# Bias by ScalarE and by 128-row matmuls, a first guess of 20 steps, and work moved across the ends of stages in a four-layer kernel

## The chip, the cores and the metric

The kernel runs on one core of a Trainium2 chip. The metric is the device time of one execution in microseconds (us). The engines are TensorE (PE in the profile; its weight loads are PEld), VectorE (DVE), ScalarE (ACT), GpSimd (POOL) and SyncE (SP), each with its own queue of instructions; SP and POOL start the DMA transfers here. Engines wait for one another by semaphores only.

## The reference

Four residual layers on x of 2 sequences × 2048 steps × 512 channels, with a condition vector c for each sequence:

```python
x = x + x * sigmoid(silu(c @ W1.T + b1) @ W2.T + b2)   # L0; its wavelet transform undoes itself
x = x + scan(tanh(x_t @ Wx + b + h @ Wh))              # L1, h starts as c
x = x + (shared_out + routed_out) / 4                  # L2: 2 shared experts, 8 routed, top 2
x = x + scan(tanh(h * (1 - alpha) + g * x_t))          # L3, g = sigmoid(h @ Wh.T + x_t @ Wz.T + b)
```

The first line gives what the reference's wavelet code amounts to, since all its bands are multiplied by the same gate. The router takes the best two of eight sigmoid scores for each of the 4096 tokens.

## The kernel before, in words

**Scans in parallel.** A scan of 2048 steps is cut into 32 segments of 64 steps for each sequence, so 64 *lanes* advance together, 64 steps long. Each lane needs the state at the end of the segment before it, which is not known. So a *first guess* runs the last steps of every segment from zero (24 in the RNN layer, the first 12 of them *rough*, with only the high f16 parts of the numbers; 28 in the leaky layer, behind another 28 rough ones that run inside the shared part before it), and then a *round* runs all 64 steps. After the round `e_diff`, the change of the states at the ends of the segments, is compared with 2^-19; only where it is larger does another round follow (`over_rounds`, L120). The profile shows one round in each layer.

**A step.** Four steps make a *chunk*. The input's share of the pre-activations of a whole chunk, 128x256 for each of four output blocks, is made in PSUM a chunk ahead, one block a step, by 12 fp32r matmuls (`bulk`, L263; 4 in a rough chunk), and one matmul of 2 rows adds the bias (L265: `b2`, the bias in two f16 parts, times `ones16`). The step's own 48 f16 matmuls (`state`, L279; 16 in a rough step) add the share of the state to 64 columns. ScalarE then does tanh twice, for the f16 high part `h_hi` (L381) and for the f32 `hist` (L383), VectorE the low part `h_lo` (L531); in the leaky layer ScalarE does the sigmoid (L372) and VectorE the products in between. Between these, ScalarE and VectorE split x of a later chunk into `x_hi` (L363) and `x_lo` (L432), and during the RNN's first guess VectorE also scales x by the gate, two quarters a step (L426).

**Start.** TensorE computes the gate of L0 (`gate_rows`, L221, and `gate_turns`, L226) behind a wait for all small inputs; meanwhile VectorE finds the scale of the recurrent weights (L473 to L484) and ScalarE brings them into f16 and fp32r (`wr_hi`, L345; `wx_hi`, L347).

**Stages.** After the RNN layer come the *first shared part* (both shared experts on half of the tokens, as 64 items; `first` L974, `second` L989; VectorE's `leave` L1347 adds a finished group of 512 tokens to x, `store_x` L845 writes it), the *routed* stage (L1593 to L1688: rows of tokens, gathered and sorted by expert, are transposed by DMA, run through their expert, and stored as y), the *second shared part* with the other half, which gathers y back by indirect DMA (L1552), and the leaky layer. Every stage is a block of its own, and every engine waits at its end for all others. Inside the first shared part the scales of the routed experts' weights are found: `spread_max` (L1021, L1023) sends two maxima over TensorE, and VectorE stands between and behind (`routed_scales`, L1244 to L1250). The rough steps inside the second shared part (`rough_step`, L1037 to L1043) have a bias matmul of 2 rows too (L1040).

The order on each engine is the order of the code; semaphore counts written out by hand hold the engines together.

## Time and profile before

| | |
|---|---|
| median of 3 runs | 2094.19 us (2093.47 to 2098.2) |
| profiled execution | 2095.79 us, of which its span is 2094.0 us |
| mean granted clock of TensorE | 0.986 |
| busy: TensorE, VectorE, ScalarE, GpSimd | 97%, 50%, 36%, 9% of the span |
| TensorE's largest waits | 11.1 us (first routed tile), 9.7 us (start) |

TensorE is busy in nearly every slice of the span, so a gain has to come out of its own row of matmuls or out of one of its gaps. The durations of overlapping matmuls add up to more than they cost, because one starts before the one ahead of it has ended; what a matmul costs is the distance between starts. The granted clock tells which of TensorE's two levels (1.2 and 2.4 GHz) held: 0.50 is the lower one throughout.

### The profile page before, as it was taken

To read this page: it belongs to the slowest core of one execution; us is meant where nothing else is said; L and a number is where in the kernel's file an instruction comes from. 1 tells how busy PE (TensorE), PEld (TensorE's weight loads), DVE (VectorE), ACT (ScalarE), POOL (GpSimd) and SP (SyncE) were. 2 spreads that over 40 slices of the span, in tenths; PEclk is the share of its full clock that TensorE was granted. 3 is DMA by queue.
4 is the path that set the end of the run, shared out by engine and by line. 5 is a ranking of instruction groups with operands and counts; after the bars stand their busy time and mean duration, and the time that the engine had idled before them with its cause. 6 is when DMAs were issued, how large, how long until landed. Compare 5 with 4: busy or idle time off the path is not lost. (4 is left out here: it accounts for less than half of the span.)

```text
span 2094.0 us, 45751 instructions
## 1 busy us (share of the span) xinstructions
PE 2025.0 (97%) x18404; PEld 1210.0 (58%) x18404; DVE 1049.7 (50%) x2186; ACT 750.2 (36%) x1584; POOL 198.7 (9%) x212
## 2 busy tenths in 40 slices
PE   7999979999999998999999989999999999999997
PEld 4999964444444443444444444444455555998886
DVE  4466646644774545111111156453653643677777
ACT  3333335423111333344444444211222222555554
POOL 0000000000065000211111121020110100000000
PEclk8999999999999999999999999999999999999999
DMA  7023326774353322999989865230230341001001
GB/s 283 3 102 120 120 87 199 218 183 137 125 181 102 141 101 94 243 202 206 204 199 206 177 210 181 76 131 11 85 103 16 97 146 71 3 3 42 40 40 44
DMA packets 250258, 258.05 MB, mean 123 GB/s; under 512 B 194312, under 2 KB 201614, under 8 KB 243440
## 3 DMA queue, kind: packets, MB, share of 16 engines
q1 hardware_dynamic: 237152, 220.27, 35.8%
q0 software_dynamic: 12944, 35.51, 6.2%
q8 instruction: 116, 1.90, 0.4%
q14 instruction: 46, 0.38, 0.1%
HBM read 153.67 MB, written 56.43 MB: 100 GB/s over the span
## 5 line engine op out<-in xcount | busy, mean ns | idle before, releaser
L974 PE MATMUL sh_p<-xh,arena 128*128 128x512 f16 x2048 | 612.1, 381 | 11.7 <-DVE xl L1224 7.5
L974 PE MATMUL sh_p<-xl,arena 128*128 128x512 f16 x1024 | 389.5, 380 | 0.0
L974 PEld LDWEIGHTS sh_p<-xh,arena 128*128 128x128 f16 x2048 | 200.9, 98 | 255.8 <-issue 14.6
L989 PE MATMUL sh_p<-sh_h_hi,arena 128*128 128x512 f16 x1024 | 306.3, 381 | 0.0
L1144 ACT ACTIVATE sh_sig<-sh_p,fac 128x512 f32<-128x512 f32 x128 | 87.9, 687 | 368.1 <-PE sh_p L974 364.2
L1632 PE MATMUL ro_pf<-arena,ro_xt 128*128 x852 | 197.6, 382 | 12.8 <-DMA ro_xt<-xh 11.1
L1688 DVE SCALAR_TENSOR_TENSOR ro_hs<-xres,fac,ro_hs 128x512 f16<-128x512 f32 x71 | 53.3, 751 | 309.1 <-ACT ro_hs L1675 309.1
L1463 DVE SCALAR_TENSOR_TENSOR sh_half_h<-sh_sig,sh_p 128x512 f32<-128x512 f32 x128 | 87.8, 686 | 221.2 <-ACT sh_sig L1144 221.2
L1150 ACT CAST sh_h_hi<-sh_full_h 128x512 f16<-128x512 f32 x128 | 79.1, 618 | 330.8 <-DVE sh_full_h L1466 330.8
L1632 PE MATMUL ro_py<-arena,ro_ht 128*128 x852 | 195.3, 379 | 0.7 <-DMA ro_ht<-ro_hs 0.7
L989 PE MATMUL sh_p<-sh_h_lo,arena 128*128 128x512 f16 x512 | 194.9, 381 | 0.0
L974 PEld LDWEIGHTS sh_p<-xl,arena 128*128 128x128 f16 x1024 | 100.6, 98 | 121.9 <-issue 1.9
L989 PEld LDWEIGHTS sh_p<-sh_h_hi,arena 128*128 128x128 f16 x1024 | 98.7, 98 | 108.6 <-issue 1.9
L1466 DVE TENSOR_TENSOR sh_full_h<-sh_half_h,sh_p 128x512 f32<-128x512 f32 x128 | 88.0, 688 | 132.2 <-PE sh_p L974 131.0
L1632 PEld LDWEIGHTS ro_pf<-arena,ro_xt 128*128 128x128 f16 x852 | 83.9, 98 | 115.4 <-issue 16.8
L1632 PEld LDWEIGHTS ro_py<-arena,ro_ht 128*128 128x128 f16 x852 | 83.4, 98 | 101.4 <-issue 1.2
L1470 DVE TENSOR_TENSOR sh_h_lo<-sh_full_h,sh_h_hi 128x512 f16<-128x512 f32 x128 | 88.6, 692 | 71.5 <-ACT sh_h_hi L1150 71.2
L263 PE MATMUL leaky_acc<-leaky_x_hi,leaky_wx_hi 128*128 128x256 f32 x368 | 112.4, 305 | 7.3 <-DVEq L497 4.0
L381 ACT ACTIVATE rnn_h_hi<-rnn_acc,rnn_inv_scale 128x256 f16<-128x256 f32 x88 | 41.7, 474 | 181.3 <-PE rnn_acc L279 181.3
L263 PE MATMUL rnn_acc<-rnn_x_hi,rnn_wx_hi 128*128 128x256 f32 x352 | 103.8, 314 | 2.6 <-ACT rnn_x_hi L363 2.5
L1552 POOL DMA_INDIRECT arena<-routed_rows,slots x64 | 62.4, 976 | 444.0 <-PE sh_px L999 395.3
L263 PE MATMUL leaky_acc<-leaky_x_hi,leaky_wx_lo 128*128 128x256 f32 x368 | 104.3, 283 | 0.0
(277 smaller groups left out, 3161.7 us busy)
## 6 DMA issues: line engine op xcount, KB each, us to landing
stage<-in_shared_w SPq DMA_DIRECT2D x29, 768.0 KB, 4.8
routed_rows<-xres SPq DMA_DIRECT2D x71, 256.0 KB, 2.5
stage<-in_norms_r SPq DMA_DIRECT2D x16, 1024.0 KB, 4.8
stage<-in_routed_w SPq DMA_DIRECT2D x16, 1024.0 KB, 4.8
stage<-in_norms SPq DMA_DIRECT2D x14, 1024.0 KB, 4.9
arena<-x SPq DMA_DIRECT2D x12, 1024.0 KB, 5.5
rnn_xs<-in_x SPq DMA_DIRECT2D x8, 1024.0 KB, 17.7
x<-xres SPq DMA_DIRECT2D x16, 512.0 KB, 2.7
```

Of the source, the lines that this page charges most:

```text
L263: nc.tensor.matmul(acc[p][:, m, :], w[:, k, cols], x[p][:, k, :], start=(m % 2 == 0 and k == 0 and x is x_hi and w is wx_hi), stop=False, ...
L381: nc.scalar.activation(h_hi[:, part, BATCH:], pre_act, ACT.Tanh, scale=in_scale).then_inc(hi_ready, 1)
L974: mm = nc.tensor.matmul(p1[u % P1][:], arena[:, w:w + P], x[slot(gl)][:, :, k, :], start=(j == 0), stop=(j == 3 * KD - 1))
L989: mm = nc.tensor.matmul(p2[m][:], arena[:, w:w + P], h[n % 2][:], start=(i == 0 and j == 0), stop=(i == HID - 1 and j == 2))
L1144: nc.scalar.activation(sig[n % 2][:], p1[2 * n % P1][:], ACT.Sigmoid, scale=fac[:, 0:1]).then_inc(sig_ready, 1)
L1150: nc.scalar.copy(h_hi[n % 2][:], full_h[n % 2][:]).then_inc(hh_ready, 1)
L1463: nc.vector.scalar_tensor_tensor(half_h[n % 2][:], sig[n % 2][:], 2.0 ** -41, p1[2 * n % P1][:], ALU.mult, ALU.mult).then_inc(p1_free, 1)
L1466: nc.vector.tensor_tensor(full_h[n % 2][:], half_h[n % 2][:], p1[(2 * n + 1) % P1][:], ALU.mult).then_inc(p1_free, 1)
L1470: nc.vector.tensor_tensor(h_lo[n % 2][:], full_h[n % 2][:], h_hi[n % 2][:], ALU.subtract).then_inc(h_ready, 1)
L1552: nc.gpsimd.indirect_dma_start(y[number % 2], None, dram["y"], bass.IndirectOffsetOnAxis(ap=slots[:, c, t:t + 1], axis=0)).then_inc(y_in[n ...
L1632: mm = nc.tensor.matmul(out, a[:, lhs + k * P:lhs + (k + 1) * P], experts[:, bass.ds(e, 1), w0 + w + k * D:w0 + w + (k + 1) * D].rearrange ...
L1688: nc.vector.scalar_tensor_tensor(hs[t % 2][:, D:2 * D], h[t % 2], fac[:, 3:4], hs[t % 2][:, 0:D], ALU.mult, ALU.subtract).then_inc(hs_read ...
```

## The change

Five things change.

1. *RNN bias.* The bias matmul of the RNN layer is gone. ScalarE writes the bias into the PSUM banks before the bulk matmuls add to it (`set_bias`, two writes of 128x512 a chunk, four at the start), and TensorE waits for `bias_set` at every second block. So that matmuls without a start flag add to what ScalarE wrote, four matmuls of `w1` mark the banks once at the start (`mark`).
2. *Bias of the leaky layer and the rough steps.* Still a matmul, but `b2` and `ones16` have 128 rows, 126 of them zero in `b2`.
3. *First guess of the RNN layer:* 20 steps, 8 of them rough, for 24 and 12; x is scaled three quarters a step. The gate's first matmuls no longer wait for `ident` and `ones`.
4. *Ends of stages.* The last `leave` and `store_x` of each shared part (now `add_shared` and `store_last`) stand in the next stage; the first two DMA transposes of the routed stage are sent at the end of the first shared part; waits for stores move from the ends of the RNN layer and the routed stage to where the data is read.
5. *Scales in turns.* `spread_max` and `routed_scales` are done in three turns, in three items that follow one another.

The core of the diff:

```diff
@@ scan_layer, TensorE
+                def mark(w):
+                    for i in range(2):
+                        for pair in (slice(0, 2), slice(2, 4)):
+                            nc.tensor.matmul(acc[i][:, pair, :], w[:, 0, 0:P], w[:, 0, :], start=True, stop=True).then_inc(marked, 1)
                 if gate:
-                    pe.wait_ge(cond_in, 48)
+                    pe.wait_ge(cond_in, 16)
                     pe.wait_ge(w1_in, 16)
                     gate_rows(cond, w1)
+                    mark(w1)
                     pe.wait_ge(row_out, 1)
+                    pe.wait_ge(ident_in, 32)
                     gate_turns()
...
+                    if gate and m % 2 == 0:
+                        pe.wait_ge(bias_set, q * 2 + m // 2 + 1)
...
-                    mm = nc.tensor.matmul(acc[p][:, m, :], b2[:, cols], ones16[:], start=False, stop=False, skip_group_check=True)
+                    if not gate:
+                        mm = nc.tensor.matmul(acc[p][:, m, :], b2[:, cols], ones16, start=False, stop=False, skip_group_check=True)
@@ scan_layer, ScalarE
+                def set_bias(p, bank):
+                    pair = slice(2 * bank, 2 * bank + 2)
+                    nc.scalar.activation(acc[p][:, pair, :], bias[:, pair].unsqueeze(2).broadcast_to([P, 2, CW]), ACT.Copy).then_inc(bias_set, 1)
...
                     nc.scalar.activation(wr_hi[:], wraw[:, 0], ACT.Copy, scale=scale[:, 0:1]).then_inc(wr_hi_ready, 1)
+                    act.wait_ge(b_ready, 1)
+                    act.wait_ge(marked, 4)
+                    for i in range(2):
+                        for bank in range(2):
+                            set_bias((i + WARM) % 2, bank)
...
+                        if gate and j == 0 and not (isinstance(q, int) and q == 0):
+                            all_read(q, s)
+                            set_bias(1 - p, 1)
+                        if gate and j == CHUNK_STEPS - 1:
+                            all_read(q, s + 1)
+                            set_bias(p, 0)
@@ scan_layer, VectorE
+                else:
+                    dve.sem_inc(x_ready, KD)
+                    ready["last_sum"]()
...
-                            for n in range(2):
-                                i = (q * CHUNK_STEPS + j) * 2 + n
+                            for n in range(3):
+                                i = (q * CHUNK_STEPS + j) * 3 + n
@@ shared_part, SP
-                store_x(PART_GROUPS - 1)
                 if first_part:
                     sp.wait_ge(stored[0], 16 * (PART_GROUPS // 2))
+                    for t in range(2):
+                        sp.wait_ge(keep["rows_in"][t], 16)
+                        sp.dma_start_transpose(turned_x(keep)[t].rearrange("p (q n) -> p q n", n=P), row_ring(keep, t)).then_inc(keep["xt_in"][t], 16)
@@ shared_part, TensorE
-                    if first_part and n == SCALE_AT:
-                        spread_max(ROUTED + 2, 2)
+                    if first_part and 1 <= n - SCALE_AT <= 2:
+                        spread_max(ROUTED + 2, 2, n - SCALE_AT - 1)
@@ shared_part, VectorE
-                leave(PART_GROUPS - 1)
@@ new functions
+def add_shared(nc, keep, part, slot):
+    for m in range(KD):
+        x = keep["xres"][slot][:, :, m, :]
+        nc.vector.scalar_tensor_tensor(x, keep["p2"][m][:].rearrange("p (c n) -> p c n", c=2), keep["fac"][:, 1:2], x, ALU.mult, ALU.add
+                                       ).then_inc(keep["p2_free"][part], 1)
+def store_last(sp, keep, part, x_out):
+    slot, c = (PART_GROUPS - 1 + part) % 2, 2 * ORDER[part][-1]
+    sp.wait_ge(keep["p2_free"][part], KD * PART_GROUPS)
+    sp.dma_start(x_out[c:c + 2].rearrange("c p k n -> p c k n"), keep["xres"][slot][:]).then_inc(keep["stored"][slot], 16)
@@ routed_part, SP
-                for t in range(2):
-                    turn_x(t)
...
+                    if t == 0:
+                        store_last(sp, keep, 0, x_out)
...
-                for i in range(2):
-                    sp.wait_ge(stored[i], 16 * ((SLOT_TILES + 1 - i) // 2))
@@ the calls
-        spent = scan_layer(nc, "rnn", l1, src["x"], x2, cond, ident, ones, 24, 12, False, 1, {**gate, **kept, "xres": xres0})
+        spent, x2_stored = scan_layer(nc, "rnn", l1, src["x"], x2, cond, ident, ones, 20, 8, False, 1, {**gate, **kept, "xres": xres0})
-                "brow": sm("brow", [1, D]), "b_lo": sm("b_lo", [1, D], F16), "b2": sm("b2", [2, D], F16), "decay": sm("decay", [P, KD]),
+                "brow": sm("brow", [1, D]), "b_lo": sm("b_lo", [1, D], F16), "b2": sm("b2", [P, D], F16), "decay": sm("decay", [P, KD]),
```

TensorE at the start of the RNN layer, before: the gate's row (`rnn_pg<-rnn_w`), its turns, then the first chunk's bulk blocks (L263) with a bias matmul (L265) behind each, and the first rough step (L279).

```order
L221 MATMUL rnn_pg<-rnn_w,cond 2x512 x4
L226 MATMUL rnn_pg<-ident,rnn_grow 128x2 x4
...
L249 MATMUL rnn_pg<-rnn_lt,rnn_sel 128x8
L263 MATMUL rnn_acc<-rnn_x_hi,rnn_wx_hi 128x256 x4
L265 MATMUL rnn_acc<-rnn_ones,rnn_b 128x256
...
L279 MATMUL rnn_acc<-rnn_h_hi,rnn_wr_hi 128x64 x16
```

The same place of TensorE after (the lines have moved: L219 and L224 are the gate, L271 the bulk, L288 the state).

```order
L219 MATMUL rnn_pg<-rnn_w,cond 2x512 x4
L231 MATMUL rnn_acc<-rnn_w 128x512 x4
L224 MATMUL rnn_pg<-ident,rnn_grow 128x2 x4
...
L255 MATMUL rnn_pg<-rnn_lt,rnn_sel 128x8
L271 MATMUL rnn_acc<-rnn_x_hi,rnn_wx_hi 128x256 x16
L288 MATMUL rnn_acc<-rnn_h_hi,rnn_wr_hi 128x64 x16
```

Four marking matmuls (L231) stand between the gate's row and its turns, and the four bulk blocks of the first chunk follow one another with no bias matmul between.

ScalarE from the recurrent weights (`rnn_wr_hi`) to the first steps, before: L381 is tanh, L363 the split of x.

```order
L345 ACTIVATE rnn_wr_hi<-rnn_wraw,rnn_scale 128x2048
L347 ACTIVATE rnn_wx_hi<-rnn_wraw,rnn_scale 128x2048
L350 ACTIVATE rnn_sig<-rnn_pre 128x8
L363 CAST rnn_x_hi<-rnn_xs 128x256 x8
L381 ACTIVATE rnn_h_hi<-rnn_acc,rnn_inv_scale 128x4x64
L363 CAST rnn_x_hi<-rnn_xs 128x256
```

The same place after, and behind the dots the first end of a chunk; L404 is tanh, L386 the split, L348 the bias write.

```order
L363 ACTIVATE rnn_wr_hi<-rnn_wraw,rnn_scale 128x2048
L348 ACTIVATE rnn_acc<-rnn_bias 128x512 x4
L370 ACTIVATE rnn_wx_hi<-rnn_wraw,rnn_scale 128x2048
L373 ACTIVATE rnn_sig<-rnn_pre 128x8
L386 CAST rnn_x_hi<-rnn_xs 128x256 x8
...
L404 ACTIVATE rnn_h_hi<-rnn_acc,rnn_inv_scale 128x4x64
L348 ACTIVATE rnn_acc<-rnn_bias 128x512
L386 CAST rnn_x_hi<-rnn_xs 128x256
L404 ACTIVATE rnn_h_hi<-rnn_acc,rnn_inv_scale 128x4x64
L348 ACTIVATE rnn_acc<-rnn_bias 128x512
L386 CAST rnn_x_hi<-rnn_xs 128x256
```

Four bias writes stand ahead of `rnn_wx_hi`; later one stands between tanh and the split of x in the last step of a chunk and in the first step of the next.

SP at the end of the first shared part and the start of the routed stage, before: L845 stores a finished group of x, the two branches are the end and the start of a block, L1593 transposes rows of tokens, L1599 hidden values.

```order
L834 DMA stage<-in_routed_w 128x2048 x11
L845 DMA x<-xres 128x2x1024
L825 UNCONDITIONAL_BRANCH
L1587 UNCONDITIONAL_BRANCH
L1593 DMA_TRANSPOSE ro_xt<-xh 128x8x128 x2
L1608 DMA stage<-in_shared_w 128x1536 x2
L1593 DMA_TRANSPOSE ro_xt<-xl 128x8x128
L1599 DMA_TRANSPOSE ro_ht<-ro_hs 128x8x128
```

The same place of SP after: L986 is the transposes that now write into `xres`, L1614 the last group's store.

```order
L864 DMA stage<-in_routed_w 128x2048 x11
L986 DMA_TRANSPOSE xres<-xh 128x8x128 x2
L855 UNCONDITIONAL_BRANCH
L1655 UNCONDITIONAL_BRANCH
L1674 DMA stage<-in_shared_w 128x1536 x2
L1661 DMA_TRANSPOSE xres<-xl 128x8x128
L1667 DMA_TRANSPOSE ro_ht<-ro_hs 128x8x128
L1614 DMA x<-xres 128x2x1024
```

The first two transposes stand ahead of the end of the block, and the store behind the third transpose and the first of the hidden values.

## Rows read from the trace of the kernel before

**Rows 1.** Waits of TensorE: line, what released it, us in total, times, longest

```profile
PE ro_pf L1632 <- DMA ro_xt<-xh: 11.1, 1, 11.1
...
PE leaky_acc L263 <- DVEq L497: 4.0, 1, 4.0
...
PE sh_p L974 <- PEq L1579: 3.2, 1, 3.2
...
PE sh_px L1021 <- DVE arena L1245: 2.5, 1, 2.5
...
PE sh_px L1023 <- DVE arena L1238: 0.7, 1, 0.7
```

**Rows 2.** Timeline of one fine RNN step: start, us, what, [idle before]

```profile
70.90 0.28 PE L263 MATMUL rnn_acc<-rnn_x_hi,rnn_wx_lo 128*128 128x256 f32 x1
...
71.02 0.28 PE L263 MATMUL rnn_acc<-rnn_x_lo,rnn_wx_hi 128*128 128x256 f32 x1
...
71.24 0.28 PE L265 MATMUL rnn_acc<-rnn_ones,rnn_b 2*128 2x256 f16 x1
...
71.45 0.66 PE L279 MATMUL rnn_acc<-rnn_h_hi,rnn_wr_hi 128*128 128x64 f16 x16
...
71.94 0.65 PE L279 MATMUL rnn_acc<-rnn_h_hi,rnn_wr_lo 128*128 128x64 f16 x16
...
74.73 0.66 PE L279 MATMUL rnn_acc<-rnn_h_hi,rnn_wr_hi 128*128 128x64 f16 x16
```

**Rows 3.** Timeline of ScalarE in RNN steps without bulk

```profile
293.31 0.47 ACT L381 ACTIVATE rnn_h_hi<-rnn_acc,rnn_inv_scale 128x256 f16<-128x256 f32 x1 [2.44 <-PE rnn_acc L279]
...
295.95 0.47 ACT L381 ACTIVATE rnn_h_hi<-rnn_acc,rnn_inv_scale 128x256 f16<-128x256 f32 x1 [1.80 <-PE rnn_acc L279]
```

**Rows 4.** The page's part 5: a group's busy us, mean ns of one, idle before

```profile
L1144 ACT ACTIVATE sh_sig<-sh_p,fac 128x512 f32<-128x512 f32 x128 | 87.9, 687 | 368.1 <-PE sh_p L974 364.2
```

**Rows 5.** Timeline of the start and of two rough steps

```profile
9.69 4.92 PE L221 MATMUL rnn_pg<-rnn_w,cond 128*2 128x512 f32 x8 [9.69 <-DMA ones<-in_ones]
...
23.23 0.21 ACT L350 ACTIVATE rnn_sig<-rnn_pre 128x8 f32<-128x8 f32 x1 [1.10 <-DVE rnn_pre L418]
...
40.18 0.66 PE L279 MATMUL rnn_acc<-rnn_h_hi,rnn_wr_hi 128*128 128x64 f16 x16
...
41.54 0.66 PE L279 MATMUL rnn_acc<-rnn_h_hi,rnn_wr_hi 128*128 128x64 f16 x16
```

**Rows 6.** Timeline of a rough leaky step inside the second shared part

```profile
1633.15 0.63 PE L1037 MATMUL sh_acc<-stage 128*128 128x64 f16 x16
1633.71 0.28 PE L1040 MATMUL sh_acc<-stage,b 2*128 2x64 f16 x4
1633.93 0.66 PE L1043 MATMUL sh_acc<-stage,leaky_wr_hi 128*128 128x64 f16 x16
```

**Rows 7.** The chain of waits through a chunk of the leaky layer: start, us, what

```profile
1884.05 0.38 ACT leaky_gt L372
...
1887.53 1.70 PE leaky_acc L263 x12
...
1890.97 1.51 PE leaky_acc L263 x12
1892.48 0.21 PE leaky_acc L265
```

**Rows 8.** Stretches: us, busy us of PE, PEld, DVE, ACT, POOL, granted clock, DMA share, GB/s

```profile
664.40:671.30 6.90, 6.04 (x16) 2.37 (x17) 1.75 (x10) 0.00 (x0) 2.18 (x3) 0.51 0.03 5
1773.60:1777.90 4.30, 4.30 (x23) 3.72 (x21) 0.85 (x3) 0.00 (x0) 0.00 (x0) 0.60 0.60 195
```

**Rows 9.** Timeline between the first shared part and the routed stage

```profile
832.13 2.72 DVE L1347 SCALAR_TENSOR_TENSOR xres<-sh_p,fac,xres 128x512 f32<-128x512 f32 x4
...
835.80 3.98 SPq L1593 DMA_TRANSPOSE ro_xt<-xh  x2
```

**Rows 10.** Waits at the end of the RNN layer (300 to 312 us)

```profile
ACT arena L1127 <- PEq L157: 7.2, 1, 7.2
```

More of the change, by code:

```diff
@@ L202, in full_round @@
                             sp.wait_ge(raw_in[i], 16 * (1 + (CHUNKS - 4) // 2))
-                    for p in range(2):
-                        wait_alone(sp, stored[p], r * (CHUNKS // 2) * 16 + 16, 16)
+                    if leaky or not isinstance(r, int):
+                        for p in range(2):
+                            wait_alone(sp, stored[p], r * (CHUNKS // 2) * 16 + 16, 16)
                 over_rounds(sp, lambda: None, full_round)
@@ L567, in warm_round @@
                         for k in range(KD):
-                            low(0, 0, SKIP, k)
+                            low(0, WARM % 2, SKIP, k)
                         for i in range(1, 4):
@@ L607, in _ @@
                 over_rounds(dve, warm_round, full_round)
-        return sems
+        return [s for s in sems if s not in stored], stored
 HID = 16
@@ L629 @@
 TOP16 = 60000.0
+X2_STORED = 16 + 16 * (CHUNKS // 2)
+Y_STORED = [16 * ((SLOT_TILES + 1 - i) // 2) for i in range(2)]
 ROWS_RING = 4
@@ L711, in shared_part @@
         p1 = [psum(f"p1_{i}", [P, GW]) for i in range(P1)]
-        p2 = [psum(f"p2_{i}", [P, GW]) for i in range(KD)]
+        p2 = keep["p2"]
         px = psum("px", [P, GW])
@@ L912, in _ @@
                     if n == 1:
+                        if not first_part:
+                            for i in range(2):
+                                sp.wait_ge(keep["y_stored"][i], Y_STORED[i])
                         load_x(1)
@@ L1016, in logits, with spread_max @@
                     mm.then_inc(px_filled, 1)
-                def spread_max(links, w):
-                    pe.wait_ge(chain, links)
-                    nc.tensor.matmul(px[0:w, 0:P], mxs[:, 0:w], ident[:], start=True, stop=True).then_inc(hop, 1)
-                    pe.wait_ge(chain, links + 2)
-                    nc.tensor.matmul(px[:, P:P + w], full[0:w, :], diag[0:w, 0:w], start=True, stop=True).then_inc(hop, 1)
+                def spread_max(links, w, turn):
+                    pe.wait_ge(chain, links + 2 * turn)
+                    if turn == 0:
+                        mm = nc.tensor.matmul(px[0:w, 0:P], mxs[:, 0:w], ident[:], start=True, stop=True)
+                    else:
+                        mm = nc.tensor.matmul(px[:, P:P + w], full[0:w, :], diag[0:w, 0:w], start=True, stop=True)
+                    mm.then_inc(hop, 1)
                 def rough_step(s):
@@ L1545, in _ @@
                 else:
+                    nc.gpsimd.memset(b2[:], 0.0).then_inc(b_zeroed, 1)
+                    for i in range(2):
+                        pool.wait_ge(keep["y_stored"][i], Y_STORED[i])
                     for number in range(8 * PART_GROUPS):
@@ L1568, in routed_part @@
         rows = [row_ring(keep, t) for t in range(RING)]
-        xt = [sb(f"xt{i}", [P, 2 * D], F16) for i in range(2)]
+        xt = turned_x(keep)
+        h = [sb(f"h{i}", [P, D])[:] for i in range(2)]
         hs = [sb(f"hs{i}", [P, 2 * D], F16) for i in range(2)]
```

123 lines of the change are left out of this document (66 added, 57 removed).

## The prediction

> **What bounds the kernel now.** I read the page first, then the waits of TensorE over the whole span, then timelines of the few steps that repeat most. The chain that ended last is almost wholly TensorE, so only what shortens TensorE's row of matmuls, or a gap in it, can move the end. The waits [rows 1] show how few gaps there are: five waits of 11.1, 4.0, 3.2, 2.5 and 0.7 us, each at the seam of two stages or at one computation of scales, and the change touches every one. The rest of the gain must come from work inside TensorE: bias matmuls and the steps of the first guess. The reader should see that ScalarE and VectorE, which take over work, have room beside TensorE in each of these places.
>
> **Bias of the RNN layer by ScalarE.** In a fine step of that layer the last bulk matmul starts at 71.02, 0.12 after the one before, the bias matmul at 71.24, the next state matmul at 71.45, and the step repeats after 3.28 [rows 2]. A matmul that is only one more of its kind costs 0.12; the bias matmul costs 0.22 to come and 0.21 to go. If the next state matmul followed the last bulk matmul at that pitch it would start at 71.14, so 0.31 is saved; if going from the fp32r bulk to the f16 state has a gap of its own as long as now, only the 0.21 between the starts of bias and state. The two gaps stand at the 2-row operand on both sides, once after fp32r and once before f16, so I take 0.31. Nothing takes its place: without bulk the steps repeat after 2.64 [rows 3], which is the loop through tanh, `h_hi` and `h_lo`, and 2.97 is still above it. The changed run has 12 + 64 = 76 fine steps, of which 72 carry a bulk: 72 × 0.31 = **22.3 us** (15.1 at 0.21).
>
> ScalarE pays with two writes of 128x512 for every four steps. The nearest row for 512 columns is 0.69 us [rows 4]. They stand behind tanh and `hist`, in two steps of four. In the shortest steps ScalarE idles 1.80 ahead of a tanh [rows 3]; a step of 2.97 gives 0.33 more, of which the split of x (256 columns as tanh, so at most 0.47) and one write of 0.69 leave about 1.0. TensorE needs the written bank only behind the 48 state matmuls of the next step, so I cost the writes at nothing. If that cover were gone, each chunk would lose at most 2 × 0.69, over 21 chunks 29 us; that is the price of a rival below.
>
> **Start and first guess.** The first guess of this layer does 8 rough and 12 fine steps in place of 12 and 12. Rough steps repeat after 1.36 (40.18 to 41.54) [rows 5], so four are worth 5.4. The four bias matmuls ahead of the first step are gone, each at least the 0.31 of a fine step: 1.3. The eight rough steps left lose theirs too; the loop through tanh holds them soon after, so I take the lower price, 0.21 each: 1.7. Against that stand four bias writes of 0.69 on ScalarE ahead of `wx_hi`, 2.8 us, of which the 1.10 that ScalarE waits for `pre` [rows 5] is cover: 1.7. Four fp32 matmuls that only mark the banks stand in TensorE's queue after the gate's first row; the gate's own four take 4.92 together at 9.69, where they waited for `ones` [rows 5]. The gate now waits for less, so it starts earlier by up to 3, which pays for most of the marks: between -0.4 and +1.3 on the gate's chain, beside the 1.7 and not on top of it; 1.9 in all. Scaling x three times a step instead of two delays the first `x_lo` by about 0.5. Sum 5.4 + 1.3 + 1.7 - 1.9 - 0.5 = **6.0** (4.5 to 8.1).
>
> **Bias of the leaky layer with 128 rows.** In the rough steps inside the second shared part the 16 input matmuls start at 1633.15, four bias matmuls with 2 rows at 1633.71 and the 16 state matmuls at 1633.93 [rows 6]. At the pitch of such matmuls (16 from 71.45 to 71.94 [rows 2], 0.03 each) the 16 would be over at 1633.63 and the four at 1633.75: 0.18 are gaps at the two changes of operand height. With 128 rows all operands are alike, and I expect the gaps to go: 28 × 0.18 = **5.0** (0 if they stay). In the leaky layer a bias matmul takes 0.21 of the chain and the 12 bulk matmuls 1.51 [rows 7], of which 0.12 each is pitch and the rest the gap ahead of the bias. Alike operands leave 0.12 and 0.12 of 0.22 and 0.21: 0.19 a step, or nothing. Steps at the head of a chunk don't gain: from the gate at 1884.05 to the bulk at 1887.53 [rows 7] runs through ScalarE and VectorE (3.48). So three steps of four gain in the 14 full chunks, 14 × 0.57 = 8.0, and the 28 warm steps gain all, 5.3, if VectorE keeps pace, which has little room there: together **13** (0 to 18).
>
> One rule bears on this. The rows show 0.22 and 0.21 around a 2-row matmul beside a pitch of 0.12 [rows 2]. The Trainium skill, "TensorE: Matmul & The Clock Gate", section "Why this matters for your kernels", says a single matmul with 32 rows takes as long as one with 128; by that the height of the operand buys nothing, and both terms, 18 us, fall away (the first rival). The same skill, "TensorEngine Tiling (Array Packing)", section "Key Properties", says that a change of tiling mode drains the engine; the gaps on both sides in the trace agree with that, if 2 rows count as another mode.
>
> **Scales in turns.** The waits of 2.5 and 0.7 go [rows 1], since a whole item of matmuls now stands between one turn and the next; and the slow stretch behind them: from 664.4 to 671.3 the granted clock was 0.51 [rows 8], with about 5 us of matmuls at the lower level, 2.5 us lost. Together **5.7** (3.2 if the clock falls all the same).
>
> **Seams.** *First shared part to routed* (TensorE idle 11.1). VectorE does the last four sums from 832.13, 2.72 long, then SP's store and the end of the block; the transposes that TensorE waits for are issued at 835.80 [rows 9]. Now sums and store stand in the next stage, and the transposes are sent before the end. VectorE's last split still ends at 832.1, so the block ends earlier by the sums and the store's issue, about 3.3; the 3.98 in which the two transposes are issued is out of the gap too, and in its place the sequencer's own loads at the start of the stage show, some 0.8 that this hid: **6.5** gained (2.7, if the landing only slides with the sums, to 8). Some 4.6 of the gap stay; the 4.0 ahead of the leaky layer were followed by a low clock too [rows 8], so I count no gain in clock here. What was moved past: the last store now runs beside the transposes of the third tile, which could cost up to 1.5.
> *Routed to second part* (idle 3.2): the block no longer waits for the last y stores to land. But the gather of y still waits for those stores, VectorE's first weighing needs the gathered y, and TensorE soon waits for what VectorE does behind it; what TensorE wins in front it partly loses there. I take **1.2** (0 to 3.2).
> *Second part to leaky* (idle 4.0): the sums of 2.7 and the store go behind the start. VectorE signals x first, so the first bulk moves up by about **3.5**. Its clock was at 0.60 from 1773.6 to 1777.9 [rows 8], 1.7 us lost after the gap; with a gap of half a us I count that as won too: **5.2** together (2 to 6).
> *RNN to first part*: ScalarE, like all, sits for TensorE's branch after the check of the guess, 7.2 [rows 10]; the dropped waits for stores were not last there: 0.
>
> **The sum.** 22.3 + 6.0 + 5.0 + 13 + 5.7 + 6.5 + 1.2 + 5.2 = 64.9. The profiled execution took 2095.8 (span 2094.0), 1.6 above the median of 2094.2: 2094.2 - 64.9 = 2029.3, which I round to **2030**.
>
> **Rivals.**
> *The gaps stay with 128 rows* (10%). A change between fp32r and f16, or of accumulation target, makes them. For: the bias follows fp32r in the scan layers. Against: in the rough steps all three blocks are f16, and the gaps are there [rows 6]. Then 18 us are missing: 2048.
> *The RNN's bias saves only 0.21* (10%): going from fp32r to f16 has a gap of its own. For: bias and bulk differ in type as well as in height there, and no row shows one without the other. Against: the same 0.22 in the rough steps, where nothing but the height differs [rows 6]. 7 us less: 2037.
> *The seams give half* (12%): the next-late thing (gather, transposes, sequencer) holds TensorE, and the clock falls at the scales in any case: half of 12.9, and 2.5, are missing: 2039.
> *Slower: a second round of the RNN* (3%). After the guess the states at the ends of the segments are compared; if the largest difference exceeds 2^-19, all 64 steps run once more. With four steps fewer the guess is poorer. In double precision, from the inputs of the reference, the largest difference is 0.02 to 0.10 of the limit with 24 steps, 0.36 to 0.39 with 20 (8 of them rough) and 8.3 with 16. So the next four steps would break it and these do not, by a factor of 2.6, but rounding in f16 pairs is not in that number. Price 64 × 2.97 = 190 us, less the 65 gained: about 2220. It decides from a difference of 2^-19 on, at one place, the check at the end of the RNN layer.
> *The bias writes hold TensorE every chunk* (1%). For: ScalarE carries tanh, `hist`, the split and in two steps of four now a write; against: about 1 us of room. 29 less, 2059; still faster.
>
> **How the numbers follow.** My forecast has 64%, with a range of its own of 2020 to 2044 (the bounds of single terms don't all go one way). The other faster cases reach from 2037 to 2059; the gaps kept in leaky and RNN together would give 2055. The range 2018 to 2052 leaves out the second round and the tails, under 2 in 10. A measurement of this kernel tells 0.2%, some 4 us, from no change. Only the second round makes it slower: 3%; within 0.2% I give 1%, out of my forecast's own tail, faster 96%.
>
> **What the new profile should show.** No matmul with 2 rows in the RNN; fine steps there at 2.97 (3.07 would mean the fp32r gap is its own); the first bulk about 1.9 later than now; 20 warm steps and one round of 64. In the leaky layer bulk and bias as 13 matmuls at one pitch, steps at 3.06, and at 3.25 if the rival holds. No wait of TensorE for `arena` at the scales and no stretch at the lower clock there; at the seams gaps of about 4.6, 2 and 0.5. Wrong outright: a second RNN round, a wait of TensorE for ScalarE's bias write in every chunk, or a layer whose steps are as long as before.

## The result and the profile after

The changed kernel takes 2035.5 us (median of 8 runs, 2034.2 to 2040.0); the kernel before, run beside it, 2098.8. The ratio is 0.970, with a 95% interval of 0.969 to 0.972. The forecast was 2030 against a median of 2094.2, a ratio of 0.969: the time is in the likeliest case's range and 5.5 us above its number. The two medians lie 63.3 us apart, where 64.9 were forecast.

The profiled execution after took 2037.2, its span is 2035.3, so between the two profiles lie 58.7 us: the profiled execution before was 3.0 below the median of its kernel in this comparison, the one after 1.7 above. Read at the ends of the stages, the 58.7 come from:

| place | forecast | between the profiles |
|---|---|---|
| RNN layer, to the first matmul of the first shared part | 28.3 | 25.0 |
| first shared part (scales in turns) | 5.7 | 5.4 |
| gap ahead of the routed stage | 6.5 | 6.9 |
| routed stage itself | up to -1.5, counted as 0 | -2.1 |
| gap ahead of the second part | 1.2 with the next row's start | 1.6 |
| second part: rough steps, and the wait behind its start | 5.0 | 3.0 |
| gap ahead of the leaky layer, its clock and its steps | 18.2 | 18.9 |
| sum | 64.9 | 58.7 |

The first line of the two pages, before and after: TensorE's busy time fell by 51.0 of the 58.7 us, its idle time by the rest, and its share stays the same.

```profile
PE 2025.0 (97%) x18404; PEld 1210.0 (58%) x18404; DVE 1049.7 (50%) x2186; ACT 750.2 (36%) x1584; POOL 198.7 (9%) x212
...
PE 1974.0 (97%) x18244; PEld 1197.2 (59%) x18244; DVE 1050.5 (52%) x2184; ACT 771.5 (38%) x1621; POOL 199.4 (10%) x211
```

A fine RNN step after, on the timeline (start, us, what); L271 is the bulk, L288 the state. The last bulk matmul of the step is at 71.69, and the state follows at the pitch of 0.12 in which the bulk matmuls follow one another. Where rows 2 had two gaps there is none, though the type still changes from fp32r to f16. The step repeats after 2.98, before 3.28.

```profile
71.57 0.28 PE L271 MATMUL rnn_acc<-rnn_x_hi,rnn_wx_lo 128*128 128x256 f32 x1
71.69 0.28 PE L271 MATMUL rnn_acc<-rnn_x_lo,rnn_wx_hi 128*128 128x256 f32 x1
71.81 0.66 PE L288 MATMUL rnn_acc<-rnn_h_hi,rnn_wr_hi 128*128 128x64 f16 x16
...
74.79 0.48 PE L288 MATMUL rnn_acc<-rnn_h_hi,rnn_wr_hi 128*128 128x64 f16 x10
```

A rough step after (L1077 input, L1080 bias, L1083 state), beside rows 6. The four bias matmuls come 0.46 after the sixteen, before 0.56, and cost 0.12, before 0.22.

```profile
1596.27 0.63 PE L1077 MATMUL sh_acc<-stage 128*128 128x64 f16 x16
1596.73 0.28 PE L1080 MATMUL sh_acc<-stage,b 128*128 128x64 f16 x4
1596.85 0.65 PE L1083 MATMUL sh_acc<-stage,leaky_wr_hi 128*128 128x64 f16 x16
```

A warm step of the leaky layer after, beside rows 7. Bulk, bias (L274) and state follow at 0.12; two bias matmuls lie 3.05 apart, in three warm steps of four. The fourth takes 3.25, and in the full round the steps inside a chunk take 3.05 to 3.11.

```profile
1744.71 0.28 PE L271 MATMUL leaky_acc<-leaky_x_lo,leaky_wx_hi 128*128 128x256 f32 x1
1744.83 0.28 PE L274 MATMUL leaky_acc<-stage,b 128*128 128x256 f16 x1
1744.95 0.40 PE L288 MATMUL leaky_acc<-stage,leaky_wr_hi 128*128 128x64 f16 x8
...
1747.88 0.28 PE L274 MATMUL leaky_acc<-stage,b 128*128 128x256 f16 x1
```

TensorE's waits after, to set beside rows 1. The two waits for the scales are gone, and 11.1, 3.2 and 4.0 at the seams have become 4.3, 1.6 and 0.4. Four rows are new or grown: 5.6 for `x_lo` in the leaky layer (before 3.0, never more than 0.4 at a time), 4.6 for `half_h` at the start of the second part (before 1.0), 4.1 for turned rows in the routed stage (before 1.6), 3.2 for `x_lo` in the RNN's first guess (before none).

```profile
PE leaky_acc L271 <- DVE leaky_x_lo L461: 5.6, 14, 0.4
PE sh_p L1012 <- DVE sh_half_h L1506: 4.6, 1, 4.6
PE ro_pf L1698 <- PEq L855: 4.3, 1, 4.3
PE ro_pf L1698 <- DMA xres<-xl: 4.1, 2, 2.4
...
PE rnn_acc L271 <- DVE rnn_x_lo L461: 3.2, 1, 3.2
...
PE sh_p L1012 <- PEq L1647: 1.6, 1, 1.6
...
PE leaky_acc L271 <- DVEq L521: 0.4, 1, 0.4
```

The start after, on the timeline: the marks stand at 13.21 behind the gate's row, four bias writes take 2.13, the first bulk starts at 28.08 (2.4 later than before). Then VectorE: each `x_lo` is followed by three scalings (1.08), the fourth `x_lo` comes at 40.11 and TensorE's first fine bulk at 40.78, after a wait of 3.17.

```profile
13.21 3.70 PE L231 MATMUL rnn_acc<-rnn_w 128*128 128x512 f32 x8
...
21.71 2.13 ACT L348 ACTIVATE rnn_acc<-rnn_bias 128x512 f32<-128x512 f32 x4
...
28.08 3.75 PE L271 MATMUL rnn_acc<-rnn_x_hi,rnn_wx_hi 128*128 128x256 f32 x16 [3.36 <-issue]
...
39.10 1.08 DVE L455 TENSOR_TENSOR rnn_xs<-rnn_xs,rnn_gate 128x256 f32<-128x256 f32 x3
40.11 0.41 DVE L461 TENSOR_TENSOR rnn_x_lo<-rnn_xs,rnn_x_hi 128x256 fp32r<-128x256 f32 x1
...
40.78 0.55 PE L271 MATMUL rnn_acc<-rnn_x_hi,rnn_wx_hi 128*128 128x256 f32 x1 [3.17 <-DVE rnn_x_lo L461]
```

Two stretches of the same execution (columns as in rows 8): after the wait for `x_lo` the granted clock is 0.50, the lower level, and after the wait for `half_h` 0.54.

```profile
41.00:46.00 5.00, 5.00 (x35) 4.91 (x36) 2.48 (x8) 0.77 (x2) 0.00 (x0) 0.50 0.00 0
...
1189.80:1193.50 3.70, 3.65 (x10) 1.34 (x11) 1.94 (x3) 2.28 (x3) 0.00 (x0) 0.54 0.52 210
```

The clock moved once more at the start, in the other direction. Before, the first four rough steps ran at the lower level, one every 2.30 (the first two lines, of the kernel before); after, the clock is at 1.00 from the second step on, one every 1.22 (the last line), and the same sixteen matmuls take 0.66 where they took 1.03. VectorE, before, had sat idle for 5.27 when it came to its first `x_lo` (the third line).

```profile
31.26 1.03 PE L279 MATMUL rnn_acc<-rnn_h_hi,rnn_wr_hi 128*128 128x64 f16 x16
...
34.00:36.00 2.00, 2.00 (x20) 1.55 (x18) 2.00 (x8) 0.77 (x2) 0.00 (x0) 0.50 1.05 424
...
41.67 0.43 DVE L432 TENSOR_TENSOR rnn_x_lo<-rnn_xs,rnn_x_hi 128x256 fp32r<-128x256 f32 x1 [5.27 <-ACT rnn_x_hi L363]
...
33.28 0.66 PE L288 MATMUL rnn_acc<-rnn_h_hi,rnn_wr_hi 128*128 128x64 f16 x16
```

The seams, on the timeline. VectorE's last sums of the first part (L1606, 2.73) now run beside the start of the routed stage, whose first matmul starts 4.27 after the last one of the part, where rows 1 had 11.1. At the start of the second part VectorE weighs y at 1187.93 and TensorE goes on at 1189.85.

```profile
802.51 2.73 DVE L1606 SCALAR_TENSOR_TENSOR xres<-p,fac,xres 128x512 f32<-128x512 f32 x4 [0.32 <-PEq L855]
...
803.36 7.04 PE L1698 MATMUL ro_pf<-arena,xres 128*128 x24 [4.27 <-PEq L855]
...
1187.93 0.49 DVE L1378 TENSOR_SCALAR arena<-arena,gsel 128x512 f32<-128x512 f32 x1 [2.44 <-DMA arena<-routed_rows,slots]
...
1189.85 0.90 PE L1012 MATMUL sh_p<-xh,arena 128*128 128x512 f16 x2 [4.60 <-DVE sh_half_h L1506]
```

### The profile page after: what moved, and what is told of

Same layout as the page of the kernel before. It is cut to its first block and busy times, and to the rows that moved or that the text cites. A ratio compares the mean times of both kernels' runs of the same rounds, so it can differ in the third digit from the quotient of the medians.

```text
span 2035.3 us, 45542 instructions
## 1 busy us (share of the span) xinstructions
PE 1974.0 (97%) x18244; PEld 1197.2 (59%) x18244; DVE 1050.5 (52%) x2184; ACT 771.5 (38%) x1621; POOL 199.4 (10%) x211
## 5 line engine op out<-in xcount | busy, mean ns | idle before, releaser
L1012 PE MATMUL sh_p<-xh,arena 128*128 128x512 f16 x2048 | 612.4, 381 | 13.4 <-DVE xl L1264 7.3
L1012 PEld LDWEIGHTS sh_p<-xh,arena 128*128 128x128 f16 x2048 | 200.9, 98 | 258.0 <-issue 13.2
L1027 PE MATMUL p<-sh_h_hi,arena 128*128 128x512 f16 x1024 | 304.5, 379 | 0.0
L1755 DVE SCALAR_TENSOR_TENSOR ro_hs<-ro_h,fac,ro_hs 128x512 f16<-128x512 f32 x71 | 53.4, 751 | 303.6 <-ACT ro_hs L1741 299.2
L1698 PE MATMUL ro_pf<-arena,xres 128*128 x852 | 197.0, 381 | 8.4 <-PEq L855 4.3
L1027 PE MATMUL p<-sh_h_lo,arena 128*128 128x512 f16 x512 | 194.0, 379 | 0.0
L1027 PEld LDWEIGHTS p<-sh_h_hi,arena 128*128 128x128 f16 x1024 | 98.3, 98 | 107.6 <-issue 0.4
L1698 PEld LDWEIGHTS ro_pf<-arena,xres 128*128 128x128 f16 x852 | 83.8, 98 | 110.7 <-issue 12.2
L271 PE MATMUL leaky_acc<-leaky_x_hi,leaky_wx_hi 128*128 128x256 f32 x368 | 111.8, 304 | 6.0 <-DVE leaky_x_lo L461 5.6
L271 PE MATMUL rnn_acc<-rnn_x_hi,rnn_wx_hi 128*128 128x256 f32 x336 | 100.2, 313 | 6.5 <-issue 3.4
L271 PE MATMUL leaky_acc<-leaky_x_hi,leaky_wx_lo 128*128 128x256 f32 x368 | 103.4, 281 | 0.0
L271 PE MATMUL leaky_acc<-leaky_x_lo,leaky_wx_hi 128*128 128x256 f32 x368 | 103.4, 281 | 0.0
```

The lines of the kernel that those rows point to most:

```text
L271: mm = nc.tensor.matmul(acc[p][:, m, :], w[:, k, cols], x[p][:, k, :], start=(not gate and m % 2 == 0 and k == 0 and x is x_hi and w is wx ...
L1012: mm = nc.tensor.matmul(p1[u % P1][:], arena[:, w:w + P], x[slot(gl)][:, :, k, :], start=(j == 0), stop=(j == 3 * KD - 1))
L1027: mm = nc.tensor.matmul(p2[m][:], arena[:, w:w + P], h[n % 2][:], start=(i == 0 and j == 0), stop=(i == HID - 1 and j == 2))
L1698: mm = nc.tensor.matmul(out, a[:, lhs + k * P:lhs + (k + 1) * P], experts[:, bass.ds(e, 1), w0 + w + k * D:w0 + w + (k + 1) * D].rearrange ...
L1755: nc.vector.scalar_tensor_tensor(hs[t % 2][:, D:2 * D], h[t % 2], fac[:, 3:4], hs[t % 2][:, 0:D], ALU.mult, ALU.subtract).then_inc(hs_read ...
```

## The experiments

Unless said otherwise an experiment edits the changed kernel, and its time is set beside 2035.5, with 2096 to 2099 for the kernel before in the same runs. The kernel before itself moved by 3 from one comparison to another, and the stages that an edit does not touch by 1 to 4 from one profile to another, so gains of a few us are read from the timelines beside the time. The height of the bias operand comes first.

**2 rows again.**

```diff
-    mm = nc.tensor.matmul(acc[p][:, m, :], b2[:, cols], ones16, start=False, ...)
+    mm = nc.tensor.matmul(acc[p][:, m, :], b2[0:2, cols], ones16[0:2], start=False, ...)
...  # and the same in rough_step
```

> The changed kernel with the bias of the leaky layer and of the rough steps at 2 rows again (the zero rows are left out of both operands); all else as changed. Theory (operand height makes the gaps): bias matmul again 0.21 to 0.22 after the matmul ahead and before the one behind, leaky steps 3.25 in place of 3.05, rough steps 0.20 longer: 28 x 0.20 + about 14, so 19 to 20 us longer than the changed kernel, some 0.979 of before. Rival (the gaps belong to a change of type or of PSUM bank, and the leaky layer gained by something else): no step changes, under 3 us.

Measured: 2055.3, ratio 0.980 (0.977 to 0.982), 20 longer. Both gaps of the rough step are back on the timeline:

```profile
1597.69 0.63 PE L1077 MATMUL sh_acc<-stage 128*128 128x64 f16 x16
1598.25 0.28 PE L1080 MATMUL sh_acc<-stage,b 2*128 2x64 f16 x4
1598.47 0.66 PE L1083 MATMUL sh_acc<-stage,leaky_wr_hi 128*128 128x64 f16 x16
```

The 126 rows of zeros are worth some 20 us, with nothing else changed. The first rival of the prediction falls.

**64 and 32 rows** (`b2[0:64]` in the leaky layer, `b2[0:32]` in the rough steps).

> The changed kernel with the leaky bias at 64 rows in place of 128 and the rough steps' bias at 32 rows. Theory (a change of operand height makes the gaps, any height below 128 counts): both gaps are back at both heights, as with 2 rows: leaky steps 3.25, bias 0.22 after the matmul ahead; 18 us longer than the changed kernel. Rival (only few rows make them): one or both stay as with 128 rows, 3.05 and 0.12.

Measured in one run: 2053.6, 18 longer. The rough step's gaps at 32 rows, on the timeline, are those of 2 rows:

```profile
1596.87 0.63 PE L1077 MATMUL sh_acc<-stage 128*128 128x64 f16 x16
1597.42 0.28 PE L1080 MATMUL sh_acc<-stage,b 32*128 32x64 f16 x4
1597.64 0.66 PE L1083 MATMUL sh_acc<-stage,leaky_wr_hi 128*128 128x64 f16 x16
```

The leaky layer, from its first matmul to its check, took 313.9 with 64 rows, 314.3 with 2 and 301.2 with 128. So in these runs the heights tried below 128, which are 2, 32 and 64, cost the same. The Trainium skill, "TensorE: Matmul & The Clock Gate", section "Why this matters for your kernels", has it that one matmul of 32 rows takes as long as one of 128. The rows agree for the duration that the profile gives one matmul (0.28 for 256 columns at 2, 64 and 128 rows), but what the kernel pays is the distance to its neighbours of 128 rows, 0.22 for 0.12, and there the measurement decides. The Trainium skill, "TensorEngine Tiling (Array Packing)", section "Key Properties", has TensorE drain at a change of tiling mode; the gaps agree with that, if every height below 128 counts as another mode than 128.

**Only the rows: the kernel before with 128-row bias matmuls everywhere**, in the RNN layer too.

```diff
-            b_lo, b2 = sb("b_lo", [1, D], F16), sb("b2", [2, D], F16)
+            b_lo, b2 = sb("b_lo", [1, D], F16), sb("b2", [P, D], F16)
-        ones16 = sb("ones16", [2, CW], F16) if gate else ready["ones16"]
+        ones16 = sb("ones16", [P, CW], F16) if gate else ready["ones16"]
...  # b2 cleared by POOL; the leaky layer's b2 and ones16 likewise
```

> The kernel before with one edit: every bias matmul, in the RNN layer too, has 128 rows (b2 zero below row 1). Theory (height alone): RNN steps 3.28 to 3.09, 76 to 80 of them, so 14 to 15 us; leaky 14, rough steps 5.6; together 33 to 35 us less than before, 0.984. What ScalarE's writes add in the RNN layer is then only the bias matmul's own pitch, 0.11 a step, 8 us. Rival (in the RNN layer the gap is one between fp32r and f16, which any f16 matmul behind the bulk must pay): RNN steps stay at 3.28 less at most 0.1, 26 us in all or less.

Measured: 2066.8, ratio 0.985 (0.983 to 0.988), some 30 less than before. The RNN step repeats after 3.09, with 0.12 on both sides of the bias (L266):

```profile
72.79 0.28 PE L264 MATMUL rnn_acc<-rnn_x_lo,rnn_wx_hi 128*128 128x256 f32 x1
72.91 0.28 PE L266 MATMUL rnn_acc<-rnn_ones,rnn_b 128*128 128x256 f16 x1
73.03 0.65 PE L280 MATMUL rnn_acc<-rnn_h_hi,rnn_wr_hi 128*128 128x64 f16 x16
...
76.12 0.35 PE L280 MATMUL rnn_acc<-rnn_h_hi,rnn_wr_hi 128*128 128x64 f16 x6
```

This is nearly half of what the whole change gained, and less than the 33 to 35 expected. By stages, between the profiles, the RNN layer gained 17.3 and the leaky layer 13.2, the second part only 1.7, and the routed stage took 2.6 longer. Of the RNN layer's 17.3, 72 steps of 0.19 are 13.7; a part of the rest is that its first rough steps ran at the upper clock, every 1.23 where they took 2.30 before, which the height is not shown to cause. What ScalarE's writes add in the RNN layer is 3.09 to 2.99, 0.1 a step or some 7 us; its cost at the start has to be paid from that. The same profile shows a wait that the next experiments turn on: with the stages' ends as before, TensorE waited 4.2 for `half_h` at the start of the second part, where the profile before had 1.0. This version and the changed kernel both clear `b2` on GpSimd (0.53) ahead of the gathers of y, the kernel before does not. The first gather is issued only 0.04 later here (3.85 for 3.81 after the last routed matmul), but the second lands at 12.5 for 9.3; whether the clearing has a part in that is not shown.

```profile
PE sh_p L976 <- DVE sh_half_h L1466: 4.2, 1, 4.2
```

**The first guess at 24 steps again** (`24, 12` for `20, 8` in the call).

> The changed kernel with the first guess of the RNN layer at 24 steps again, 12 of them rough. Prediction's theory (four rough steps are worth what they last): four steps of 1.22 more, 4.9 us longer than the changed kernel. Rival (the shorter rough part only uncovers VectorE's wr_lo, wx_lo and x_lo, for which TensorE waits 3.17 and then runs at the lower clock until 46.5): that wait and the slow stretch vanish, so within 1 us of the changed kernel.

Measured: 2042.5, ratio 0.973 (0.970 to 0.976), 7 longer by the medians and 5.4 by the spans. The wait for `x_lo` is 2.2 instead of 3.2, so most of it does not come from the short rough part. In the profile the four more rough steps take 4.9, and 2.0 of that come back by the shorter wait and the shorter stretch at the lower clock. The RNN layer as a whole is 2.5 longer; the rest of the 5.4 lies in stages that the edit does not touch (routed stage 1.9, second part 1.3). The result stands between the theory and its rival.

```profile
PE rnn_acc L271 <- DVE rnn_x_lo L461: 2.2, 1, 2.2
```

**Scales in one item again** (`spread_max` and `routed_scales` with all turns at the first item).

> The changed kernel with the routed scales done in one item again (both hops and all of VectorE's links at the first of the three items). Theory: TensorE waits about 2.5 and 0.7 and then runs some 5 us at the lower clock, 5.4 us longer than the changed kernel. Rival (the clock has nothing to do with that gap): 3.2 longer.

Measured: 2044.6, ratio 0.974 (0.972 to 0.977), 9 longer. The first shared part grew by 5.9, 512.5 to 518.4, with both waits and the lower clock back. The other 3 us lie in the stages behind, none more than 2.2 longer, and are not explained by this edit.

```profile
PE sh_px L1060 <- DVE arena L1282: 2.5, 1, 2.5
PE sh_px L1062 <- DVE arena L1286: 0.7, 1, 0.7
...
643.00:646.00 3.00, 3.00 (x8) 1.06 (x7) 0.32 (x2) 0.00 (x0) 0.58 (x1) 0.50 0.05 12
```

**The last sums at the ends of the parts again.**

```diff
                 else:
                     dve.sem_inc(x_ready, KD)
-                    ready["last_sum"]()
...
+                leave(PART_GROUPS - 1)          # end of shared_part, VectorE
...
-                add_shared(nc, keep, 0, (PART_GROUPS - 1) % 2)   # routed_part, VectorE
```

> The changed kernel with the last four sums of each shared part (L1606) again at that part's end; stores, early transposes and dropped waits stay as changed. Theory (the sums stood on the way at both seams): TensorE's gap ahead of the routed stage 4.3 to about 7.0, ahead of the leaky layer 0.4 to about 3.1, and there a stretch at the lower clock worth up to 1.7: 5.4 to 7.1 us longer. Rival (the gap ahead of the routed stage was the transposes' and the barrier's, the sums ran beside them): only the second seam, 2.7 to 4.4 longer.

Measured: 2044.3, ratio 0.974 (0.973 to 0.976), 9 longer. The gaps are 6.9 and 3.1, and the clock behind the second is 0.57:

```profile
PE ro_pf L1698 <- PEq L854: 6.9, 1, 6.9
...
PE leaky_acc L271 <- DVEq L521: 3.1, 1, 3.1
...
1735.70:1739.70 4.00, 3.98 (x20) 3.89 (x21) 1.51 (x5) 0.00 (x0) 0.24 (x1) 0.57 0.65 262
```

So the sums were on the way at both seams, 2.6 and 2.7, and the leaky layer, with its clock at the lower level behind the gap, is 1.6 longer; 1 to 2 us of the 9 are not in these three places. The other 4.3 of the 6.9 that the first seam gained are left to the early transposes, the store and the end of the block, which no run takes apart.

**No scaling in the first chunk.**

```diff
-                                i = (q * CHUNK_STEPS + j) * 3 + n
-                                if i < (CHUNKS - 4) * KD:
+                                i = ((q - 1) * CHUNK_STEPS + j) * 3 + n
+                                if 0 <= i < (CHUNKS - 4) * KD:
```

> The changed kernel with no quarter of x scaled in the first chunk of the RNN's first guess; the 48 quarters follow, three a step, in the 16 steps after it. Theory (three scalings of 0.36 between each x_lo and the next make TensorE wait 3.2 for the first fine chunk): last x_lo of the four about 2.8 to 3.2 earlier, the wait down to at most 0.5; 2.7 us less than the changed kernel, up to 5.4 where the lower clock behind the wait goes as well. Rival (wr_lo and wx_lo, 2.34 each, are what x_lo waits for, the scalings are beside the way): under 0.5 less.

Measured: 2032.8, ratio 0.969 (0.967 to 0.971), 2.7 less by the medians, 6.1 by the spans. The intervals of this ratio and of the changed kernel's meet, but the timeline tells them apart: the RNN layer, to the first matmul of the first part, took 279.3, in the eight profiles with the same code there 283.6 to 286.8. The wait is 0.96, and the clock behind it stayed at 1.00.

```profile
36.37 0.36 PE L271 MATMUL rnn_acc<-rnn_x_hi,rnn_wx_hi 128*128 128x256 f32 x1 [0.96 <-DVE rnn_x_lo L461]
```

**Marks ahead of the gate.**

```diff
+                    pe.wait_ge(zeroed, 2)
+                    mark()                       # eight matmuls of h_lo, cleared, 128x256
                     pe.wait_ge(cond_in, 16)
                     pe.wait_ge(w1_in, 16)
                     gate_rows(cond, w1)
-                    mark(w1)
```

> The changed kernel with the PSUM banks marked by eight matmuls of zeros (h_lo as cleared) ahead of the gate's first matmul, while TensorE waits for w1 anyway, in place of four matmuls of w1 behind it. Theory (the marks, 3.70 from 13.21, stand between the gate's row and its turns, for which ScalarE's copy is ready at 13.90): the turns start at about 13.9 in place of 16.84 and the first bulk 2.9 earlier; 2.9 us less. Rival (VectorE's reduction of the recurrent weights, over at 12.30, and ScalarE's row of bias writes and wx_hi set the first bulk): under 1 us less.

Measured: 2034.1, ratio 0.969 (0.968 to 0.971), 1.5 less, which the intervals don't tell from nothing. The timeline does: the first bulk starts at 24.83, ahead of all profiled executions with the marks behind the gate's row (26.3 to 28.1), and the RNN layer took 282.2, below the 283.6 to 286.8 of the eight with the same code as the change. The turns of the gate start at 13.59, where they started at 16.84.

```profile
24.83 0.77 PE L275 MATMUL rnn_acc<-rnn_x_hi,rnn_wx_hi 128*128 128x256 f32 x2 [3.36 <-issue]
```

**The first weighing of y, later.** First behind VectorE's next split of weights, at the end of the first item:

```diff
-                if not first_part:
-                    weigh(*jobs(1)[0])
                 for n in range(ITEMS):
...
+                        if n == 0:
+                            weigh(*jobs(1)[0])
```

> The changed kernel with VectorE's first weighing of the gathered y moved from ahead of the first item of the second part to behind its products. Theory (y lands 9 to 13 us after the last routed matmul whatever stands ahead of it, and VectorE's products of the first item stand behind the weighing, so TensorE waits 4.6 to 5.8 for half_h): the wait goes, and the stretch at the lower clock behind it; 4.6 to 7 us less than the changed kernel. Rival (TensorE then waits as long for the transposed y one item later): within 1 us.

Measured: 2036.0, ratio 0.971 (0.969 to 0.972), no change, as the rival had it. The wait moved to another row:

```profile
PE sh_px L1037 <- DVE arena L1380: 3.3, 1, 3.3
...
PE sh_p L1012 <- DVE sh_half_h L1504: 0.9, 1, 0.9
```

The weighing now stood behind a split that waited 3.4 for ScalarE. So it was put in between, ahead of that split and behind the first item's products:

> The changed kernel with the first weighing of y between VectorE's products of the first item and its split of the next weights (moved behind that split, the weighing came at 15.2 us after the last routed matmul and TensorE waited 3.3 for the transposes of y). Theory (only what stands between y's landing, some 9.5 to 10.8 after the last routed matmul, and TensorE's need counts): wait for half_h at most 0.9, no wait for y's transposes, the second products of the first item at about 16 after the last routed matmul in place of 18.8 to 21; 3 to 5 us less. Rival (whatever waits there, something else holds TensorE, and the time does not move): under 1 us less, as measured for the other place.

Measured: 2031.9, ratio 0.969 (0.967 to 0.971), 3.6 less by the medians and some 2 by the ratios, which the intervals don't tell from nothing. The profile does: the second part took 544.7, in the seven profiles with the weighing ahead of the first item and 128 rows 549.2 to 551.4. Both waits are short:

```profile
PE sh_p L1012 <- DVE sh_half_h L1504: 0.9, 1, 0.9
...
PE sh_px L1037 <- DVE arena L1380: 0.7, 1, 0.7
```

The second products of the first item (the matmuls that read `h_hi`) start 13.4 after the last routed matmul; with the weighing at its place in the change it was 18.8 to 21.0 in all executions profiled, in the kernel before 16.9, and 21.7 in its version with 128 rows. The gathered y landed 9.6 to 10.8 after that matmul in all twelve profiles of the changed kernel and its variants.

**The last store of the first part, later** (behind the fourth tile of the routed stage, the load behind it after the sixth).

> The changed kernel with the store of the first part's last group sent after the fourth tile of the routed stage in place of the first, and the load into the same buffer after the sixth. Theory (that store delays the transposes of the fourth tile, for which TensorE waits 2.0 to 3.3): waits of TensorE for the turned rows down from 3.4 to 4.4 in all to 1.6, as before; the routed stage 373 to 374 us long in place of 375.0 to 377.7. Rival (the gathers of rows are late on their own: the kernel before with the bias at 128 rows took 375.5 for the stage, without that store): the stage stays between 375 and 377.

Measured in one run: 2034.1. The stage took 374.1, other executions with the early store 374.5 to 377.7; the waits for turned rows were 2.7 in all, with the store early mostly 3.4 to 5.4, but 2.8 in the profile of the three edits below. This doesn't tell the store from the spread of the row gathers.

**Three edits together** (marks ahead, no scaling in the first chunk, weighing in between).

> The changed kernel with three edits together: banks marked ahead of the gate, no scaling of x in the first chunk, the first weighing of y between the first item's products and the next split. If each is worth what its own run showed (1.5, 2.8 and 3 to 5 us): 7 to 9 us less than the changed kernel, 0.966 of before. Rival (the lower clock behind one wait takes back what another edit gains): 3 to 4 us less.

Measured: 2024.4 (2023.2 to 2026.2), ratio 0.966 (0.964 to 0.968), 11 less than the changed kernel by the medians and some 9 by the ratios, as the kernel before was 2.9 faster in these runs: about the 7 to 9 that were expected as the sum of the three. The waits for `x_lo` and `half_h` are 1.0 and 0.9. It is the fastest version tried.

## Why the prediction was right or wrong

- *RNN bias.* The mechanism and its bound held: no gap between fp32r and f16, the step 2.99 where 2.97 was forecast, 72 × 0.29 = 20.9 for 22.3. The rival of 0.21 a step falls. In the steps ScalarE's writes held nobody: TensorE has no wait for them in the profile; one took 0.60, where 0.69 was taken.
- *Start and first guess.* Net 4.1 for 6.0, and that it came so near is luck, since two misses cancel. "Scaling x three times a step instead of two delays the first `x_lo` by about 0.5" is the step that failed: the wait was 3.2, and in all profiled executions but one with a wait of 2 us or more there the lower clock followed. VectorE was still busy with `wr_lo` and `wx_lo` and then put three scalings of 0.36 between one `x_lo` and the next, so that the fourth came three times 1.08 later than without them; the run without them in the first chunk showed it. The third scaling alone is 3 × 0.36 = 1.1 of that, for the 0.5 taken; two scalings there were before too, but ahead of slower and more rough steps, where VectorE had 5.3 to spare. The last four rough steps, which carry this wait, took 13.9 where they took 9.4. The other miss went the other way: the prediction read 1.36 a step, less 0.21, from rough steps at the upper clock, but in the profile before the first four ran at the lower one and took 8.9; after they took 5.3, a gain of 3.6 where 0.8 was counted. What let the clock rise sooner stays open: all profiles but the single one of the kernel before have these steps at 1.22 to 1.23 from the second one on. The first bulk came 2.4 later, for 1.9; with the same code its start varies by 1.8 from execution to execution. That the earlier start of the gate "pays for most of the marks" is wrong: the gate's row started 2.7 earlier but ended only 1.3 earlier (13.28 for 14.61), the marks took 3.70 behind it, and the gate's turns came 1.6 later. With the marks ahead of the gate the first bulk came at 24.8 and 25.9, against 26.3 to 28.1.
- *128 rows.* Both terms held, 0.20 a rough step for 0.18 and 15.3 with the clock for 14.7 in the leaky layer. Not all warm steps gained, though: the fourth of each chunk stays at 3.25. In the full round two of three steps take 3.10 and 3.11 instead of 3.05; the chain of waits there runs through VectorE, as was feared.
- *Scales.* 5.4 for 5.7, with the clock at 1.00 through the stretch.
- *First seam.* 6.9 for 6.5. The stage behind is 2.1 longer than in the profile before, about as much as was held possible, but the old code took 375.5 in the run with 128 rows; what of it the moved store costs stays open.
- *Second seam.* The step "what TensorE wins in front it partly loses there; I take 1.2" failed. TensorE won 1.6 in front and lost more than that behind: the second products of the first item come 18.8 after the last routed matmul, before 16.9, so 1.9 was lost in all. y landed no earlier (9.6 for 9.3), and TensorE, which before did the first products partly at the lower clock, caught up with VectorE, waited 4.6 and then had the lower clock. That the gather holds this seam was right; that TensorE would still come out ahead was not. The profile before has by far the shortest wait there (1.0, against 4.2 in the old arrangement with 128 rows); whether that is chance or comes from the clearing of `b2`, which it alone lacks, is not shown, so how much of the 1.9 is work of the moved waits stays open. The run with the weighing in between shows where the loss can be had back.
- *Third seam, and the end of the RNN layer.* 3.65 for 3.5, and the clock stayed up. From the check of the guess to the first matmul of the first part nothing moved by more than 0.3, as forecast.

No further round of the RNN took place: 20 warm steps and one round of 64 in the profile.

## What to carry to other kernels

A bias matmul of 2 rows between matmuls of full height took 0.43 from the neighbour ahead to the neighbour behind here, and 0.24 with rows of zeros; try the zeros before thinking of another engine for it, which saved another 0.10. Where a gap is closed, look at what the engine will run into next: here the gain of one seam and a part of the gain at the start went into waits of VectorE's order, not of its speed. Work that is put in "where the engine is idle" should be counted in the order in which it stands between two things that someone waits for.

## What the runs showed of the hardware that was not expected

- Bias operands of 2, 32 and 64 rows cost the same gaps beside matmuls of 128 rows, some 0.10 on each side (0.21 to 0.22 from start to start, where 128 rows have 0.12).
- The granted clock after the same wait of 3.2 to 3.6 for `x_lo` was 0.50 for 5 us in one execution, and in another (2 rows again, 3.3) it stayed at 1.00. From the fifth rough step to the first fine one the two took 13.9 and 11.5, so single profiles differ by 2.4 us at one place with the same code.
- VectorE's first weighing, which waits for the gathered y, started 9.6 to 10.8 us after the last routed matmul in nine profiles with the same code at that place.
